# A graph network's attention loop: found tiles 8 and 7 in turn, gathers without pacing, stepped one-hot comparisons

## The chip, the cores and the metric

The kernel runs on one core of one Trainium2 chip. The metric is device time in microseconds, from one launch to its end. TensorE (PE; PEld is its loading of weights), VectorE (DVE), ScalarE (ACT), GpSimd (POOL) and SyncE (SP) each run their own list of instructions and meet at semaphores.

## The reference

Two layers of a graph network on 12,500 nodes with 32 features and 400,000 edges, sorted by destination. The first layer computes messages from edge attributes and source rows and sums them by destination, then normalizes. The second, the attention layer, is what the change is about:

```python
def _L1_gnn_ref(h, attn_w, src, dst):
    s_src = h @ attn_w[:d]
    s_dst = h @ attn_w[d:]
    e = s_src[src] + s_dst[dst]
    e = jnp.where(e >= 0, e, LEAKY_SLOPE * e)
    m = jax.ops.segment_max(e, dst, num_segments=N)
    ex = jnp.exp(e - m[dst])
    denom = jax.ops.segment_sum(ex, dst, num_segments=N)
    alpha = ex / denom[dst]
    out = jax.ops.segment_sum(h[src] * alpha[:, None], dst, num_segments=N)
    return out
...
x = _layernorm(x + _L0_gnn_ref(x, edge_index, edge_attr_4, edge_attr_8, 12500, ...), axis=-1)
x = _layernorm(x + _L1_gnn_ref(x, L1_gnn_attn_w, src, dst), axis=-1)
```

## The kernel before

Each of 128 partitions holds 3125 consecutive edges. The attention stage takes them in 125 blocks of 25 tiles; a tile is one edge of every partition, 128 edges. Two blocks make a pair (62 pairs, and one block behind them), and `k`, 0 or 1, says which of two buffers a block uses. For each edge the stage needs the source's row of 33 numbers (32 features and a score) from a table of nodes. It gets these rows in two ways.

*Gathered tiles.* GpSimd issues one indirect DMA for each of the first 17 tiles of a block (`gather_block`, line 507; the helper's line is 475). It writes into `ring[:, k, t, :]`. It waits at a block's start until the block two back has used its half of `ring` (`ring_used`), and ahead of tiles 4, 8 and 12 until TensorE has found a number of tiles of the block (`PACE, LAG = 4, 2`).

*Found tiles.* The last 8 tiles (`PT`) are looked up by matmuls. The table lies in SBUF as 7 groups of 14 rows per partition, as a high and a low part. VectorE makes one-hot matrices (`one_hot`, line 1243): it compares the row `qb[k]`, which holds for each edge the number of its slot, with a group's slot numbers, once for each of 7 groups (line 1250). A block's 8 tiles lie in two chunks of 4 (`CHUNKS`), 512 columns each, with one buffer `hot(c)` per chunk. TensorE multiplies each tile's one-hot matrix with the 14 parts of the table (`find_rows`, line 651, matmuls at line 660) into one PSUM bank per tile (`found[i]`: six in `tpw`, two in `hid`). VectorE then multiplies the result with a mask (line 1265) and sums over the 14 rows (line 1273) into `ring`; this is `pick`, line 1254. A block's first comparisons for the next block come behind tile 3's sum, the second ones at the end of `pick`.

`softmax_block` (line 1279) then waits until the block's gathers have landed (`ring_in[k]`) and all its tiles are summed (`picked_ready`), and does the scores (line 1284), the running maximum, the products with the weights (line 1307) and the scans (line 1320); ScalarE does the exponentials and copies the result out. SyncE loads the next slots and indices (`next_block`) and stores the result (`store_block`).

On VectorE the order is written out: `pick` of a block with the next block's comparisons in it, `softmax_block` of the block, and so on.

A few lines outside the loop are named below. Lines 906 and 907 split `x_stage` into a high part (a cast) and a low part (a subtraction): the source is read as 32 rows of 14 elements with a step of 32 words, the output is contiguous. Lines 1226 and 1227 do the same to the table, with 33 rows of 14 and a step of 33 words. Line 1139 copies 131 numbers to every 24th word of `keep`. Line 887 adds a constant to contiguous numbers.

Of the kernel before, what the change touches and what calls it, by code (L numbers as in the profile page):

```python
# [5 lines left out]
ALU = mybir.AluOpType  # L6
# [7 lines left out]
P = 128  # L14
# [30 lines left out]
BLOCKS = T // BT  # L45
PAIRS = BLOCKS // 2
# [2 lines left out]
BJ = NJ // NBATCH  # L49
SJ = 512 // D  # L50
PT = 8
PA = GT * MUL * 3 * MUL
GT1 = BT - PT
PC = PT * P
BC = BJ * TW
CHUNKS = ((0, (PT + 1) // 2), ((PT + 1) // 2, PT))
SPLITS = 2
ROUND = 12582912.0
assert PT == 8 and NBATCH * BJ == NJ and BC <= 512 and BC % 2 == 0
TPAD = (ITERS + 1) * SLOTS * GT  # L60
# [10 lines left out]
assert XROWS * 2 >= ITERS + 3 and BX % 2 == 0 and BX <= 512 and FIRST_FOUND == 2  # L71
BLOCK_STEPS = 6
PART = 6
PACE, LAG = 4, 2
BIG = 1.0e30
EPS = 1e-5

# [1 line left out]
def build(nc, x, x_wide, x_t, src, src_pe, src_rows, src_pex, src_rowsx, dst, dst_firsts, dst_edges, sh, radial_t, w1, b1, w2, b2, w3, b3, w_self,  # L79
# [17 lines left out]
    with ExitStack() as ctx:  # L97
# [19 lines left out]
        slot_of = bases[:, 1 + BJ:1 + BJ + NBATCH]  # L117
# [29 lines left out]
        filled = big[:, 2 * T:3 * T]  # L147
        qb = [big[:, 3 * T + i * PC:3 * T + (i + 1) * PC] for i in range(2)]
        assert 3 * T + 2 * PC <= TPAD * 4
# [120 lines left out]
        def hot(c):  # L270
            first_tile, end_tile = CHUNKS[c]
            return hot_f[:, NBATCH * P * first_tile:NBATCH * P * end_tile].rearrange("p (g e) -> p g e", g=NBATCH)
# [48 lines left out]
        ring_in = [sem(f"ring_in{i}") for i in range(2)]  # L321
# [4 lines left out]
        found_ready, found_used = sem("found_ready"), sem("found_used")  # L326
        mask_ready, picked_ready = sem("mask_ready"), sem("picked_ready")
# [5 lines left out]
        def rows_until(it):  # L333
            if isinstance(it, int) and it == 0:
                return 16 * HALF_TILES
            return it * (16 * (HALF_TILES - 1)) + 16 * (HALF_TILES + 1)

        block = ctx.enter_context(nc.Block())

        @block.sync  # L340
        def _(sp):
# [99 lines left out]
            def next_block(b, pair, k):  # L441
                sp.wait_ge(hot_ready[1], b + 1)
                sp.dma_start(qb[k], qrows[bass.ds(b + 2, 1), :].to_broadcast([P, PC])).then_inc(qb_in[k], 16)
                sp.wait_ge(ring_in[k], pair * (16 * GT1) + 16 * GT1)
                sp.dma_start(idx1[:, k, :], src[:, bass.ds(b * BT + 2 * BT, BT)]).then_inc(idx1_in[k], 16)

            def store_block(b, k):
# [25 lines left out]
        def _(pool):  # L473
# [33 lines left out]
            def gather_block(b, pair, k):  # L507
                pool.wait_ge(ring_used, b + 1)
                pool.wait_ge(idx1_in[k], pair * 16 + 16)
                pool.nop(nofuse=True)  # L510
                for t in range(GT1):
                    if t % PACE == 0 and t < GT1 - 1:
                        pool.wait_ge(found_ready, b * PT + PT + t // PACE * 2 - LAG)
                        pool.nop(nofuse=True)
                    gather(ring[:, k, t, :], table[:, :], idx1[:, k, t:t + 1]).then_inc(ring_in[k], 16)

            def patch(scan, width, layer):
# [55 lines left out]
        def _(pe):  # L573
# [69 lines left out]
            for j in range(NJ):  # L643
                n, at = j // SJ, j % SJ
# [3 lines left out]
                if at == SJ - 1 or j == NJ - 1:  # L648
                    mm.then_inc(self_ready, 1)

            def find_rows(b):

                for c, (first_tile, end_tile) in enumerate(CHUNKS):
                    pe.wait_ge(hot_ready[c], b + 1)
                    for i in range(first_tile, end_tile):
                        pe.wait_ge(found_used, b * PT + i + 1)
                        at = (i - first_tile) * P
                        for g in range(NBATCH):
                            for s in range(SPLITS):
                                mm = pe.matmul(found[i][:, 0:BC], hot(c)[:, g, at:at + P], split(s, g),  # L660
                                               start=g == 0 and s == 0, stop=g == NBATCH - 1 and s == SPLITS - 1)
                        mm.then_inc(found_ready, 1)
# [1 line left out]
            pe.wait_ge(splits_ready, NBATCH)  # L664
            turn(hid[0:1, 1, 0:P], filled[:, T - 1:T], P)
            turn(hid[:, 1, 0:1], cr[2][0:1, :], 1)
            with pe.Fori(0, BLOCKS) as b:
                find_rows(b)
            turn(hid[0:TW, 1, 0:P], ends[:, 0, :], P)
            turn(hid[0:TW, 1, P:2 * P], ends[:, 1, :], P)  # L670
            turn(hid[:, 1, 0:TW], cr[5][:, :], TW)
# [167 lines left out]
        def _(dve):  # L839
# [400 lines left out]
            link(dve.memset(run[:, 0, 0, SW - 1:SW], -BIG))  # L1240
            dve.sem_inc(row0_ready, 1)

            def one_hot(b, n, k, c):

                first_tile, end_tile = CHUNKS[c]
                if c == 0:
                    dve.wait_ge(qb_in[k], n * 16 + 16)
                dve.wait_ge(found_ready, b * PT + end_tile)
                for g in range(NBATCH):
                    ins = dve.tensor_scalar(hot(c)[:, g, :], qb[k][:, first_tile * P:end_tile * P],  # L1250
                                            slot_of[:, g:g + 1], None, ALU.is_equal)
                ins.then_inc(hot_ready[c], 1)

            def pick(b, n, k):

                edges = bass.ds(b * PT, PT)
                dve.tensor_tensor(mask[:, k, :, :], amod[:, edges].unsqueeze(2).to_broadcast([P, PT, BJ]),
                                  iota.unsqueeze(1).to_broadcast([P, PT, BJ]), ALU.is_equal).then_inc(mask_ready, 1)
                dve.wait_ge(mask_ready, b + 1)

                def keep_one(i):
                    dve.wait_ge(found_ready, b * PT + PT + i + 1)
                    if i > 1:
                        dve.wait_ge(picked_ready, b * PT + i - 1)
                    dve.tensor_tensor(picked[i % 2], found[i][:, 0:BC].rearrange("p (w a) -> p w a", a=BJ),  # L1265
                                      mask[:, k, i:i + 1, :].to_broadcast([P, TW, BJ]), ALU.mult).then_inc(found_used, 1)

                keep_one(0)
                for i in range(PT):
                    if i + 1 < PT:  # L1270
                        keep_one(i + 1)
                    dve.wait_ge(found_used, b * PT + PT + i + 1)
                    dve.tensor_reduce(ring[:, k, GT1 + i, :], picked[i % 2], AX, ALU.add).then_inc(picked_ready, 1)  # L1273
                    if i + 1 == CHUNKS[0][1]:
                        one_hot(b + 1, n + k, 1 - k, 0)
                one_hot(b + 1, n + k, 1 - k, 1)

            def softmax_block(b, pair, k):
                n = b * BLOCK_STEPS
                edges = bass.ds(b * BT, BT)  # L1280
                top = run[:, k, :, SW - 1]
                dve.wait_ge(ring_in[k], pair * (16 * GT1) + 16 * GT1)
                dve.wait_ge(picked_ready, b * PT + PT)
                dve.tensor_tensor(score[:, 0, :], ring[:, k, :, D], filled[:, edges], ALU.add)\
                   .then_inc(block_step, 1)
                dve.wait_ge(block_step, n + 1)
# [19 lines left out]
                for f in range(0, D, MUL):  # L1306
                    ins = dve.tensor_tensor(acc[:, f:f + MUL, :].rearrange("p f t -> p t f"),
                                            acc[:, D, :].unsqueeze(2).to_broadcast([P, BT, MUL]),
                                            ring[:, k, :, f:f + MUL], ALU.mult)
# [8 lines left out]
                for f in range(0, TW, PART):  # L1318
                    part = slice(f * BT, min(f + PART, TW) * BT)
                    ins = dve.tensor_tensor_scan(got_f[k][:, part], decay_f[:, part], acc_f[:, part], 0.0,  # L1320
                                                 ALU.mult, ALU.add)
                ins.then_inc(scanned1, 1)

            for c in range(2):
                one_hot(0, 0, 0, c)
            with dve.Fori(0, PAIRS) as pair:
                for k in range(2):
                    pick(pair * 2 + k, pair, k)
# [126 lines left out]
```

## Time and profile before

| | us |
|---|---|
| median of 3 runs | 7274.72 (7274.11 to 7276.74) |
| the profiled execution | 7278.96 |
| its span, first to last instruction | 7277.2 |

| engine | busy us | share of the span |
|---|---|---|
| PE | 6275.7 | 86% |
| DVE | 6504.4 | 89% |
| ACT | 2816.4 | 39% |
| POOL | 5341.0 | 73% |

The shares mix three stages: the first layer up to some 4000 us, a short passage, the attention loop from about 4150 to 7110 us, and a tail. The loop is read by itself below. Matmuls are pipelined, so the mean of one is longer than the distance between two; the distance is read from their count in a stretch. In a row by line the numbers behind the bar are busy us, mean ns of one instruction, and idle us of the engine ahead of them; in a timeline the bracket is the idle time before an instruction and what ended it, and a row with x7 merges seven.

### The profile page before, as it was taken

Reading aid. Unit: us, or ns where it says so; the run is one execution under the profiler, and the core shown is the slowest. Engines: PE = TensorE matmul, PEld = TensorE weight load, DVE = VectorE, ACT = ScalarE, POOL = GpSimd, SP = SyncE. Lnnn points to the kernel's source line nnn. Section 1 sums busy time; section 2 is a strip of 40 time slices with the busy share of each in tenths; the row PEclk is TensorE's granted clock in tenths of the full one; section 3 lists DMA queues with packets and bytes.
Section 4 is the critical chain, followed back from the end, with each engine's and each line's share of the span. In section 5 each row is a group of like instructions: output and inputs, shape, how many; then the busy total and the mean of one; then the engine's idle time right before and its main releaser. Section 6 shows DMA issues by size and latency. Waiting matters only on the chain.

```text
span 7277.2 us, 93450 instructions
## 1 busy us (share of the span) xinstructions
PE 6275.7 (86%) x26126; PEld 5016.5 (69%) x26126; DVE 6504.4 (89%) x11130; ACT 2816.4 (39%) x4982; POOL 5341.0 (73%) x5400
## 2 busy tenths in 40 slices
PE   7888888888888888888882199999999999999990
PEld 5666666665666666665652188888888888888880
DVE  8999999999999999999995288888888888888883
ACT  5666666666666666655550011111111111111110
POOL 7777777777777777777775677777777777777775
PEclk8999999999999999999995599999999999999995
DMA  2222222222222222211112022222222222222221
GB/s 73 49 50 54 50 50 50 54 50 50 49 50 54 51 50 50 48 42 41 41 44 55 16 55 52 53 55 55 50 55 55 50 55 55 52 52 55 55 50 24
DMA packets 318657, 363.23 MB, mean 50 GB/s; under 512 B 157446, under 2 KB 259510, under 8 KB 317962
## 3 DMA queue, kind: packets, MB, share of 16 engines
q0 software_dynamic: 175840, 136.07, 11.9%
q1 hardware_dynamic: 142794, 226.94, 9.2%
q14 instruction: 18, 0.15, 0.0%
q8 instruction: 5, 0.08, 0.0%
HBM read 251.38 MB, written 111.20 MB: 50 GB/s over the span
## 4 chain that ended last, share of the span: by engine, by line
PE 41%; DVE 34%; issue 15%; POOL 8%; DMA 1%; DVEq 0%; ACT 0%; POOLq 0%; SPq 0%; ACTq 0%
PE tpw L660 30%; PE hid L660 10%; DVE prod L963 8%; DVE prod L954 6%; POOL early L475 4%; POOL msgs L475 3%; DVE early L975 2%; DVE early L981 2%; DVE red L981 2%; DVE red L975 2%; DVE early L1062 2%; DVE msgs L1024 2%; POOL starts L479 1%; DVE bprod L936 1%; DVE tmp L987 1%
## 5 line engine op out<-in xcount | busy, mean ns | idle before, releaser
L475 POOL DMA_INDIRECT early<-in_x_wide,idx x2870 | 2777.5, 968 | 915.7 <-issue 812.5
L475 POOL DMA_INDIRECT prod<-table,idx x2125 | 2166.1, 1019 | 813.9 <-issue 651.0
L660 PE MATMUL tpw<-highs,hot 128*128 128x462 f32 x5250 | 1967.5, 375 | 11.6 <-DVE hot L1250 11.6
L660 PE MATMUL tpw<-lows,hot 128*128 128x462 f32 x5250 | 1952.4, 372 | 0.0
L591 PE MATMUL tpw<-w3s,early 128*128 128x256 f32 x6252 | 1726.4, 433 | 241.9 <-DVE prod L963 241.5
L591 PEld LDWEIGHTS tpw<-w3s,early 128*128 128x128 f32 x6252 | 1301.7, 215 | 752.4 <-DVE prod L963 395.1
L660 PEld LDWEIGHTS tpw<-highs,hot 128*128 128x128 f32 x5250 | 991.9, 189 | 141.2 <-issue 11.7
L660 PEld LDWEIGHTS tpw<-lows,hot 128*128 128x128 f32 x5250 | 986.2, 188 | 110.2
L816 ACT ACTIVATE big<-diff 128x25 f32<-128x25 f32 x125 | 28.3, 226 | 2212.7 <-DVE diff L1303 2212.7
L683 ACT ACTIVATE early<-hid,b2s 64x384 f32<-64x384 f32 x1042 | 600.7, 576 | 704.7 <-PE hid L581 697.0
L601 PE MATMUL hid<-x_highs,hotx 128*128 128x448 f32 x1792 | 700.9, 391 | 69.8 <-DVE pickedx L1054 66.0
L601 PE MATMUL hid<-x_lows,hotx 128*128 128x448 f32 x1792 | 728.2, 406 | 0.0
L1250 DVE TENSOR_SCALAR hot<-big,bases 128x512 fp32r<-128x512 f32 x1764 | 723.1, 482 | 0.2 <-DVE prod L1240 0.2
L954 DVE TENSOR_TENSOR prod<-tpw,early 128x1152 f32<-128x1152 f32 x521 | 701.5, 1346 | 0.2 <-issue 0.2
L577 PE MATMUL hid<-early,w1s 16*128 16x384 f32 x1044 | 492.3, 552 | 242.0 <-DMA early<-in_radial_t 221.6
L963 DVE TENSOR_TENSOR prod<-tpw,hv 128x1152 f32<-128x1152 f32 x521 | 699.5, 1343 | 0.0
L660 PE MATMUL hid<-highs,hot 128*128 128x462 f32 x1750 | 655.2, 374 | 0.0
L660 PE MATMUL hid<-lows,hot 128*128 128x462 f32 x1750 | 650.2, 372 | 0.0
L1273 DVE TENSOR_REDUCE prod<-prod 128x33 f32<-128x462 f32 x1000 | 613.5, 624 | 0.0
L1265 DVE TENSOR_TENSOR prod<-tpw,mask 128x462 f32<-128x462 f32 x750 | 467.0, 636 | 39.1 <-PE tpw L660 10.9
L601 PEld LDWEIGHTS hid<-x_highs,hotx 128*128 128x128 f32 x1792 | 338.7, 189 | 219.6 <-issue 100.5
L708 ACT ACTIVATE hotx<-nearx,bases 128x256 fp32r<-128x256 f32 x903 | 458.8, 508 | 29.5
(186 smaller groups left out, 7985.0 us busy)
## 6 DMA issues: line engine op xcount, KB each, us to landing
big<-qrows SPq DMA_DIRECT2D x126, 512.0 KB, 4.6
scan<-prod SPq DMA_DIRECT2D x125, 425.0 KB, 2.5
scan<-sums SPq DMA_DIRECT2D x130, 384.0 KB, 2.4
early<-in_x_wide,idx POOLq DMA_INDIRECT x2870
prod<-table,idx POOLq DMA_INDIRECT x2125, 2.4
qbx<-qx SPq DMA_DIRECT2D x131, 128.0 KB, 3.1
early<-in_radial_t SPq DMA_DIRECT2D x262, 48.0 KB
sh<-in_sh SPq DMA_DIRECT2D x131, 48.0 KB
```

The costliest lines, as they stand in the source:

```text
L475: return pool.indirect_dma_start(out=dest, out_offset=None, in_=source, in_offset=bass.IndirectOffsetOnAxis(ap=index, axis=0))
L577: pe.matmul(hid[:, 0, 0:HC], w1s[:, :], rad[:, k, :], start=True, stop=True).then_inc(layers_done, 1)
L591: mm = pe.matmul(tpw_v(b)[:, t, :], hid2[:, b, at:at + P], w3s[:, :], start=True, stop=True)
L601: mm = pe.matmul(hid[:, 1, 0:BX], hotx[m][:, g, h * P:(h + 1) * P], x_split(s, g), start=g == 0 and s == 0, stop=g == NBATCH - 1 and s == ...
L660: mm = pe.matmul(found[i][:, 0:BC], hot(c)[:, g, at:at + P], split(s, g), start=g == 0 and s == 0, stop=g == NBATCH - 1 and s == SPLITS - 1)
L683: ins = act.activation(hid2[0:HR, b, half * HC:(half + 1) * HC], hid[units, 0, 0:HC], ACT.Silu, bias=b2s[units, :])
L708: ins = act.activation(hotx[m][:, g, :], nearx[(m + g) % 2][:, :], ACT.Relu, scale=-2.0, bias=one)
L954: dve.tensor_tensor(prod_a[b].rearrange("p (t w u) -> p t w u", t=GT, w=MUL), w[:, :, 0:3 * MUL * MUL].rearrange("p t (w u) -> p t w u", w ...
L963: dve.tensor_tensor(prod_b[b].rearrange("p (t i w u) -> p t i w u", t=GT, i=3, w=MUL), w[:, :, 3 * MUL * MUL:].rearrange("p t (w u) -> p t ...
L1250: ins = dve.tensor_scalar(hot(c)[:, g, :], qb[k][:, first_tile * P:end_tile * P], slot_of[:, g:g + 1], None, ALU.is_equal)
L1265: dve.tensor_tensor(picked[i % 2], found[i][:, 0:BC].rearrange("p (w a) -> p w a", a=BJ), mask[:, k, i:i + 1, :].to_broadcast([P, TW, BJ]) ...
L1273: dve.tensor_reduce(ring[:, k, GT1 + i, :], picked[i % 2], AX, ALU.add).then_inc(picked_ready, 1)
```

## The change

Blocks with k = 0 keep 8 found tiles of 25; blocks with k = 1 find 7 and gather 18. The waits of GpSimd inside a block go, and the constants with them; the one at its start stays. The comparison goes over the same columns in another order: its operands are written as 128 edges by 4 (or 3) tiles, so that from one element to the next the step is 128 columns, on the input and on the output. The counts of found tiles that the engines wait for follow from the new numbers, and TensorE's loop goes over pairs.

```diff
 PT = 8
+SKIP = (0, 1)
 GT1 = BT - PT
 PC = PT * P
+GATHERED = tuple(GT1 + n for n in SKIP)
+FOUND_IN_PAIR = 2 * PT - sum(SKIP)
...
-PACE, LAG = 4, 2
...
+        def found_until(pair, k, i):
+
+            return pair * FOUND_IN_PAIR + (PT + k * (PT - SKIP[0]) + i - SKIP[k])
...
             def next_block(b, pair, k):
...
-                sp.wait_ge(ring_in[k], pair * (16 * GT1) + 16 * GT1)
+                sp.wait_ge(ring_in[k], pair * (16 * GATHERED[k]) + 16 * GATHERED[k])
...
                 pool.wait_ge(ring_used, b + 1)
                 pool.wait_ge(idx1_in[k], pair * 16 + 16)
                 pool.nop(nofuse=True)
-                for t in range(GT1):
-                    if t % PACE == 0 and t < GT1 - 1:
-                        pool.wait_ge(found_ready, b * PT + PT + t // PACE * 2 - LAG)
-                        pool.nop(nofuse=True)
+                for t in range(GATHERED[k]):
                     gather(ring[:, k, t, :], table[:, :], idx1[:, k, t:t + 1]).then_inc(ring_in[k], 16)
...
-            def find_rows(b):
+            def find_rows(b, pair, k):
...
-                    for i in range(first_tile, end_tile):
-                        pe.wait_ge(found_used, b * PT + i + 1)
+                    for i in range(max(first_tile, SKIP[k]), end_tile):
+                        pe.wait_ge(found_used, pair * FOUND_IN_PAIR + (1 + k * PT + i))
...
-            with pe.Fori(0, BLOCKS) as b:
-                find_rows(b)
+            with pe.Fori(0, PAIRS) as pair:
+                for k in range(2):
+                    find_rows(pair * 2 + k, pair, k)
+            find_rows(BLOCKS - 1, PAIRS, 0)
...
-            def one_hot(b, n, k, c):
+            def one_hot(found_before, n, k, c):
 
                 first_tile, end_tile = CHUNKS[c]
+                start_tile = max(first_tile, SKIP[k])
                 if c == 0:
                     dve.wait_ge(qb_in[k], n * 16 + 16)
-                dve.wait_ge(found_ready, b * PT + end_tile)
+                dve.wait_ge(found_ready, found_before)
                 for g in range(NBATCH):
-                    ins = dve.tensor_scalar(hot(c)[:, g, :], qb[k][:, first_tile * P:end_tile * P],
-                                            slot_of[:, g:g + 1], None, ALU.is_equal)
+                    ins = dve.tensor_scalar(
+                        hot(c)[:, g, (start_tile - first_tile) * P:].rearrange("p (t e) -> p e t", e=P),
+                        qb[k][:, start_tile * P:end_tile * P].rearrange("p (t e) -> p e t", e=P),
+                        slot_of[:, g:g + 1], None, ALU.is_equal)
                 ins.then_inc(hot_ready[c], 1)
 
             def pick(b, n, k):
 
+                tiles = range(SKIP[k], PT)
...
-                keep_one(0)
-                for i in range(PT):
+                keep_one(SKIP[k])
+                for i in tiles:
                     if i + 1 < PT:
                         keep_one(i + 1)
...
             def softmax_block(b, pair, k):
...
-                dve.wait_ge(ring_in[k], pair * (16 * GT1) + 16 * GT1)
-                dve.wait_ge(picked_ready, b * PT + PT)
+                dve.wait_ge(ring_in[k], pair * (16 * GATHERED[k]) + 16 * GATHERED[k])
+                dve.wait_ge(picked_ready, found_until(pair, k, 0))
```

## Rows read from the trace of the kernel before

**Rows 1.** Stretches of the span: length, busy time of PE, PEld, DVE, ACT, POOL, PEclk, DMA.

```profile
0.00:4000.00 4000.00, 3317.65 (x12120) 2379.34 (x12120) 3886.02 (x4859) 2361.48 (x4408) 2980.10 (x3079) 0.91 0.21 50
...
5000.00:6000.00 1000.00, 1000.00 (x4742) 891.92 (x4742) 860.65 (x2070) 151.90 (x189) 731.84 (x720) 1.00 0.22 53
...
7110.00:7277.00 167.00, 1.06 (x4) 0.47 (x4) 51.06 (x133) 6.30 (x15) 100.02 (x100) 0.50 0.11 23
```

**Rows 2.** Who waited for whom, 5000 to 6000 us: total, times, longest us.

```profile
DVE prod L1265 <- PE hid L660: 103.7, 86, 1.8
POOL prod L475 <- issue: 220.6, 656, 0.7
POOL prod L475 <- PE tpw L660: 47.7, 64, 1.1
```

**Rows 3.** Gathers and comparisons by line, 5000 to 6000 us; last row ns min/median/max.

```profile
L475 POOL DMA_INDIRECT prod<-table,idx x720 | 731.8, 1016 | 268.3 <-issue 220.6 <-PE tpw L660 47.7
...
L1250 DVE TENSOR_SCALAR hot<-big,bases 128x512 fp32r<-128x512 f32 x593 | 243.2, 482 | 0.0
...
L475 POOL DMA_INDIRECT prod<-table,idx x720: 938/945/1286, 5000.1 to 5999.0; - x180
```

**Rows 4.** VectorE's timeline in one block: start us, us, instruction, [idle before <-releaser].

```profile
5514.68 0.64 DVE L1265 TENSOR_TENSOR prod<-tpw,mask 128x462 f32<-128x462 f32 x1
...
5515.89 0.64 DVE L1265 TENSOR_TENSOR prod<-tpw,mask 128x462 f32<-128x462 f32 x1
...
5518.20 2.86 DVE L1250 TENSOR_SCALAR hot<-big,bases 128x512 fp32r<-128x512 f32 x7
...
5531.93 1.95 DVE L1307 TENSOR_TENSOR big<-big,prod 128x200 f32<-128x200 f32 x4 [0.29 <-ACT big L816]
```

**Rows 5.** GpSimd's timeline in the same block.

```profile
5514.63 0.94 POOL L475 DMA_INDIRECT prod<-table,idx  x1 [0.94 <-PE tpw L660]
...
5518.37 1.22 POOL L475 DMA_INDIRECT prod<-table,idx  x1 [0.30 <-issue]
...
5519.90 1.28 POOL L475 DMA_INDIRECT prod<-table,idx  x1 [0.31 <-PE tpw L660]
...
5521.48 0.95 POOL L475 DMA_INDIRECT prod<-table,idx  x1 [0.30 <-issue]
...
5532.35 1.26 POOL L475 DMA_INDIRECT prod<-table,idx  x1 [0.68 <-issue]
```

**Rows 6.** VectorE by line and shape, whole span: stepped casts, and flat ones.

```profile
L1226 DVE CAST highs<-sums 128x462 fp32r<-128x462 f32 x7 | 6.9, 984 | 1.0
...
L907 DVE TENSOR_TENSOR x_lows<-x_stage,x_highs 128x448 fp32r<-128x448 f32 x7 | 6.5, 929 | 0.2
...
L906 DVE CAST x_highs<-x_stage 128x448 fp32r<-128x448 f32 x7 | 3.8, 536 | 0.0
...
L887 DVE TENSOR_SCALAR prod<-prod 128x1000 f32<-128x1000 f32 x1 | 0.7, 681 | 0.0
...
L887 DVE TENSOR_SCALAR prod<-prod 67x512 f32<-67x512 f32 x1 | 0.4, 424 | 0.0
...
L1139 DVE COPY keep<-enter 128x131 f32<-128x131 f32 x1 | 0.3, 328 | 0.0
```

**Rows 7.** VectorE's timeline: two stepped casts ahead of the loop.

```profile
40.01 0.55 DVE L906 CAST x_highs<-x_stage 128x448 fp32r<-128x448 f32 x1
...
3933.96 0.98 DVE L1226 CAST highs<-sums 128x462 fp32r<-128x462 f32 x1
```

**Rows 8.** GpSimd's timeline: the gathers that begin inside these two casts.

```profile
40.27 1.11 POOL L475 DMA_INDIRECT early<-in_x_wide,idx  x1 [0.30 <-issue]
...
3934.27 0.94 POOL L475 DMA_INDIRECT msgs<-scan,end_i  x1 [0.30 <-issue]
```

More of the change, by code:

```diff
@@ L1261, in keep_one @@
                 def keep_one(i):
-                    dve.wait_ge(found_ready, b * PT + PT + i + 1)
-                    if i > 1:
-                        dve.wait_ge(picked_ready, b * PT + i - 1)
+                    dve.wait_ge(found_ready, found_until(n, k, i + 1))
+                    if i > SKIP[k] + 1:
+                        dve.wait_ge(picked_ready, found_until(n, k, i - 1 - PT))
                     dve.tensor_tensor(picked[i % 2], found[i][:, 0:BC].rearrange("p (w a) -> p w a", a=BJ),
                                       mask[:, k, i:i + 1, :].to_broadcast([P, TW, BJ]), ALU.mult).then_inc(found_used, 1)
-                keep_one(0)
-                for i in range(PT):
+                keep_one(SKIP[k])
+                for i in tiles:
                     if i + 1 < PT:
                         keep_one(i + 1)
-                    dve.wait_ge(found_used, b * PT + PT + i + 1)
+                    dve.wait_ge(found_used, found_until(n, k, i + 1))
                     dve.tensor_reduce(ring[:, k, GT1 + i, :], picked[i % 2], AX, ALU.add).then_inc(picked_ready, 1)
                     if i + 1 == CHUNKS[0][1]:
-                        one_hot(b + 1, n + k, 1 - k, 0)
-                one_hot(b + 1, n + k, 1 - k, 1)
+                        one_hot(found_until(n, k, i + 1), n + k, 1 - k, 0)
+                one_hot(found_until(n, k, PT), n + k, 1 - k, 1)
             def softmax_block(b, pair, k):
@@ L1324, in _ @@
             for c in range(2):
-                one_hot(0, 0, 0, c)
+                one_hot(PT, 0, 0, c)
             with dve.Fori(0, PAIRS) as pair:
```

## Prediction

> **What bounds the kernel now.** I first read the stretches of the span [rows 1]. The edit touches only the loop of the attention stage: the first 4000 us and the tail have other code. Between 5000 and 6000 us TensorE is busy for all 1000 us, at the full granted clock, with 4742 matmuls. A block has 112 (8 found tiles, 7 groups, 2 halves), so a block takes 112 x 1000/4742 = 23.62 us and a pair of blocks 47.24 us. The 1000 us hold 42.3 blocks.
>
> Next the waits of the same stretch [rows 2], to see how far behind TensorE the others are. VectorE waits 103.7 us for found tiles, 2.45 us a block, so its own chain needs 21.17 us a block. GpSimd's idle time is 220.6 + 47.7 us. Its ordinary gap between two gathers is 0.30 us [rows 5]; the 64 gathers put down to TensorE have such a gap too, so 47.7 - 64 x 0.30 = 28.5 us are real waits, 0.67 us a block. **GpSimd therefore needs 22.95 us of each 23.62: it is the nearest follower, only 3% behind.** That is the first thing to see.
>
> The second is why GpSimd is so slow. A gather lasts 0.945 us in the median but 1.016 on average [rows 3]. The timelines show where the difference comes from [rows 4, 5]: seven one-hot comparisons run from 5518.20 to 5521.06; the gathers that begin in them, at 5518.37 and 5519.90, last 1.22 and 1.28 us, the one after them 0.95. The gather at 5532.35 (1.26) begins inside the products of L1307. So a gather that begins during certain VectorE instructions waits for the end of the running one. Per pair that is 34 x (1.016 - 0.945) = 2.41 us; about 0.33 us a block belongs to L1307 and its neighbours, so the comparisons cost GpSimd 2.41 - 0.67 = 1.74 us a pair.
>
> **The change part by part.** There are 62 pairs; the 125th block stays at 8 tiles. All prices are per pair.
>
> *One found tile fewer.* TensorE loses 14 matmuls, 14 x 0.211 = 2.95 us, and would need 44.29 us. VectorE loses a product and a reduction, one step of 5515.89 - 5514.68 = 1.21 us [rows 4]: 42.34 - 1.21 = 41.1 us. GpSimd gains a gather, 0.945 + 0.30 = 1.25 us: 2 x 22.95 + 1.25 = 47.15 us. The gain on the engine that sets the pace is thus given to the engine that follows it: with comparisons as they are, a pair would go from 47.24 to 47.15 us. The added gather is one more transfer of 128 rows a pair; the DMA engines are busy for 0.22 of the time [rows 1], so I price it at nothing, and at 1.25 us of issue if it weren't.
>
> *Waits inside a block gone.* Only the waits that really stop GpSimd are worth anything, the 0.67 us a block already taken out; at the other paced gathers the gap is the usual 0.30. What remains is the wait at a block's start (gap 0.68 at 5532.35), also in the 22.95. Without the waits GpSimd may run up to two blocks ahead, but an engine with 47 us of work in a 47 us pair builds no lead. No new wait is added. When GpSimd is late, VectorE stops ahead of the scores (L1284); the next block's products and comparisons stand behind it, and TensorE waits for these.
>
> *TensorE's loop over pairs, the counts of found tiles.* The same waits with other numbers. TensorE shows no idle time at a block's turn now, so I price the longer loop at nothing; a gap of, say, 0.3 us would hide under GpSimd.
>
> *The stepped comparisons.* 21 of 28 a pair handle 512 columns, 7 now 384. Flat ones start every (2.86 - 0.48)/6 = 0.397 us [rows 3, 4]. The trace has no comparison that steps on both sides. Its price comes from casts [rows 6]. Flat, a column costs (681 - 424)/(1000 - 512) = 0.527 ns, with 154 ns fixed. The cast L906 steps 32 words on its source: (536 - 154)/448 = 0.853 ns a column. The tensor-tensor form of the same layout, L907, takes 929, so L906 still moves two columns at a time. L1139 steps 24 words on its output: (328 - 154)/131 = 1.33 ns. L1226 (33 outer rows, against 32) takes 984 for 462 columns, 1.80 ns: one column at a time. I take L906: same output type, an even outer count (128 here), a power of two as step. Then 512 columns take 0.397 + 512 x 0.000326 = 0.564 us and 384 take 0.397 - 128 x 0.000527 + 384 x 0.000326 = 0.455. VectorE gets 21 x 0.167 + 7 x 0.058 = 3.9 us more: 45.0 us, still covered by GpSimd's 47. The ends: unchanged price, 41 us; L1139's price (0.808 and 0.638), 41.1 + 10.3 = 51.4 us; L1226's (1.05 and 0.82), 57.7 us.
>
> Does the step free GpSimd? The early timelines say no for the two-column form: a gather that begins at 40.27 inside the L906 at 40.01 lasts 1.11 us; one that begins at 3934.27 inside the L1226 of 0.98 us lasts 0.94 [rows 7, 8]. So either the comparison stays fast and shuts GpSimd out, now longer, or it frees GpSimd and is dear. The Trainium skill, "VectorE: DVE Perf Modes", section "What auto-detection actually checks", ties the two-port mode to even outer counts in SBUF and not to the step; by it the stepped comparison (128) keeps the mode, as the L906 row also has it.
>
> What a longer hold costs: with phases unknown, a gather waits half a comparison. In 7 x 0.564 = 3.95 us fit 3.95/(1.247 + 0.282) = 2.6 gathers, 0.73 us; three such groups 2.19; the short group 3.19/(1.247 + 0.228) x 0.228 = 0.49. Together 2.7 us instead of 1.74: GpSimd needs 47.15 + 0.95 = 48.1 us. No wait at all would be 45.4 us; L1139's price gives 5.1 us of waiting, 50.5 us, below VectorE's 51.4.
>
> **Sum.** TensorE 44.3, VectorE 45.0, GpSimd 48.1 us: the pair goes from 47.24 to 48.1, 62 x 0.88 = 55 us more. The profiled execution (7278.96 us, span 7277.2) would become 7334; the median of the runs, 4.2 us below it, 7329.
>
> **The rivals.**
>
> 1. *As summed, GpSimd late.* 47.5 to 49.4 us, up to +135 us. Chance 0.42.
> 2. *In step.* A gather cycle is 1.247 us. If a comparison takes at least 0.623 us, two of them fill a cycle and each gather begins just as one ends; GpSimd falls to about 47.2 and VectorE rises to 41.1 + 21 x 0.226 + 7 x 0.10 = 46.6. Within 10 us of before: 7275. For it: it lies between L906 and L1139; against: phases must hold. The skill's "Vector Engine (DVE) Microarchitecture Reference", section 5.2, has 1.98 against 1.054 ns a column when every stream hops; that would be 0.63 us. Chance 0.15.
> 3. *The other side: the step does free GpSimd while the comparison stays below 0.61 us.* It decides as soon as the comparisons cost GpSimd less than 1.8 us a pair. Then GpSimd needs 45.4 and VectorE 45.0 to 46.1: 62 x 1.5 = 93 us less, 7180 (7160 to 7210). For it: no row steps on both sides, so how the port is shared then isn't shown; against: L906 with its 1.11 us gather. Chance 0.23.
> 4. *Dear comparisons.* L1139's price: VectorE 51.4, +258 us, 7533 (chance 0.06); L1226's: 57.7, +650 us (0.04).
> 5. *The step costs and frees nothing:* 47.15, 7269. Chance 0.06.
> 6. *Both costs vanish and TensorE stays the bound:* 44.29, -183 us, 7092. Against: the added gather alone exceeds it. Chance 0.04.
>
> **How the numbers follow.** The likeliest is the first, 7329. The range takes in it, the second, the fifth and most of the third: 7170 to 7430; outside lie the fourth, the sixth and edges, about 0.2. About 0.2% (15 us) is what a measurement can tell from no change. Faster: the third, the sixth, and edges of the first and second, 0.32. Same: most of the second, the fifth, an edge of the first, 0.19. Slower: the rest of the first, and the fourth, 0.49.
>
> **What would show it.** Right: L1250 at about 0.65 us on average for 512 columns (now 0.48), gathers at about 1.04, GpSimd without gaps over 0.7 us, VectorE waiting at L1284 for gathered rows, TensorE idle some 3.8 us a pair ahead of L660. Wrong: gathers at 0.95 (third rival), L1250 near 1 us (fourth), TensorE never idle (sixth). TensorE's clock was 0.91 where it was busy for 3318 of 4000 us [rows 1]; should it fall in the loop too, the 3.8 us of idle time cover a slowdown to 0.92 of full speed.

## The result, and the profile after

The changed kernel takes **7823.24 us** (median of 4 runs, 7804.68 to 7848.74) against 7275.0 us for the kernel before (4 runs): a ratio of 1.0756 with a 95% interval of 1.073 to 1.0782, 548 us slower. The forecast was 7329 us, its range ended at 7430. The sign was right, the size wrong by ten times (+548 us against +54). The profiled execution is the longest of the four (7848.74 us, span 7846.9).

The code has moved by a few lines: gathers are at L481, comparisons at L1256, TensorE's matmuls at L663, the scores at L1293. First the same stretch of the loop as in [rows 1], columns as there:

```profile
5000.00:6000.00 1000.00, 851.36 (x3706) 744.97 (x3705) 811.75 (x1702) 126.36 (x158) 810.98 (x621) 0.91 0.19 46
```

Before, TensorE was never idle. Now it is idle for 149 us of 1000, and GpSimd issues 621 gathers where it issued 720. A pair has 35 gathers, so it takes 35 x 1000/621 = 56.4 us instead of 47.24. Over 62 pairs the 9.12 us make 565 us, nearly the whole difference between the two profiled executions (570 us).

Who waits for whom in this stretch, as in [rows 2]:

```profile
POOL prod L481 <- issue: 189.3, 621, 0.3
DVE score L1293 <- DMA prod<-table,idx: 153.4, 35, 6.7
PE tpw L663 <- DVE hot L1256: 148.6, 36, 7.3
```

Read from below: TensorE waits for comparisons, 4.1 us a block; VectorE, which makes these, waits at the scores for gathered rows, 4.4 us a block; and GpSimd, which gathers them, never waits for anything: 189.3 us are the usual 0.3 us ahead of each gather. GpSimd sets the pace. What it spends its time on is in the lines by form, and the minimum, median and maximum (ns) of its gathers, as in [rows 3]:

```profile
L481 POOL DMA_INDIRECT prod<-table,idx x621 | 811.1, 1306 | 189.3 <-issue 189.3
...
L1256 DVE TENSOR_SCALAR hot<-big,bases 128x512 fp32r<-128x512 f32 x374 | 256.2, 803 | 0.0
...
L1256 DVE TENSOR_SCALAR hot<-big,bases 128x384 fp32r<-128x384 f32 x126 | 56.5, 615 | 0.0
...
L481 POOL DMA_INDIRECT prod<-table,idx x621: 940/945/4982, 4999.9 to 5998.5; - x156
```

The median gather is what it was, 945 ns. The mean has gone from 1016 to 1306 ns, and the longest from 1286 to 4982 ns. The delay thus sits in a few very long gathers (51 of the 621 take 3 us or more), and the timelines of one pair show where these are (VectorE first, then GpSimd; as in [rows 4, 5]):

```profile
5511.08 3.13 DVE L1256 TENSOR_SCALAR hot<-big,bases 128x384 fp32r<-128x384 f32 x7
...
5518.08 4.86 DVE L1256 TENSOR_SCALAR hot<-big,bases 128x512 fp32r<-128x512 f32 x7
5527.17 0.21 DVE L1293 TENSOR_TENSOR score<-prod,big 128x25 f32<-128x25 f32 x1 [4.23 <-DMA prod<-table,idx]
...
5537.76 4.55 DVE L1256 TENSOR_SCALAR hot<-big,bases 128x512 fp32r<-128x512 f32 x7
...
5546.39 4.92 DVE L1256 TENSOR_SCALAR hot<-big,bases 128x512 fp32r<-128x512 f32 x7
```

```profile
5511.34 3.00 POOL L481 DMA_INDIRECT prod<-table,idx  x1 [0.30 <-issue]
...
5517.13 0.94 POOL L481 DMA_INDIRECT prod<-table,idx  x1 [0.31 <-issue]
5518.38 4.69 POOL L481 DMA_INDIRECT prod<-table,idx  x1 [0.30 <-issue]
5523.37 0.94 POOL L481 DMA_INDIRECT prod<-table,idx  x1 [0.30 <-issue]
...
5538.43 1.44 POOL L481 DMA_INDIRECT prod<-table,idx  x1 [0.30 <-issue]
5540.17 2.26 POOL L481 DMA_INDIRECT prod<-table,idx  x1 [0.30 <-issue]
...
5546.48 4.95 POOL L481 DMA_INDIRECT prod<-table,idx  x1 [0.30 <-issue]
```

Take the group of seven comparisons from 5518.08 to 5522.94. The gather that begins in the first of them, at 5518.38, ends at 5523.07. Less its own 0.945 us it got going at 5522.13, and the seventh comparison began at about 5518.08 + 6 x 0.677 = 5522.14. **It did not wait for the end of the running comparison but through nearly the whole group.** Before, gathers at the same place took 1.22 and 1.28 us [rows 5]. The group at 5537.76 is a milder case, with one gather let in between.

From a group's length the distance from one comparison to the next follows: (4.86 - 0.80)/6 = 0.677 us for 512 columns, where it was 0.397, and (3.13 - 0.615)/6 = 0.42 us for 384. On average over the stretch a group of 512 takes 7 x 256.2/374 = 4.80 us, which makes the distance 0.665 us.

TensorE's clock shows its idle time as well. Two stretches of 5 us, in and behind one wait for comparisons of the group at 5537.76 (columns as above):

```profile
5535.00:5540.00 5.00, 1.78 (x9) 1.25 (x7) 4.79 (x9) 0.12 (x1) 3.95 (x4) 0.96 0.62 184
5540.00:5545.00 5.00, 2.56 (x7) 2.25 (x8) 4.79 (x9) 0.00 (x0) 4.15 (x3) 0.50 0.14 32
```

TensorE stands idle for 5.66 us (3.22 and 2.44 us of the two stretches). In the second of them the granted clock is at the lower of its two levels (0.50, that is 1.2 GHz), also when the matmuls begin again at 5542.44; from 5550 to 5555 us it is back at 1.00. Such stretches make the mean 0.91 in the loop where it was 1.00. This lengthens TensorE's part, but GpSimd, which sets the pace, doesn't wait for TensorE.

### The profile page after: what moved, and what is told of

The parts are those of the page before. It is cut to its first block, busy times and chain, and to the rows that moved or that the text cites. A ratio compares the mean times of both kernels' runs of the same rounds, so it can differ in the third digit from the quotient of the medians.

```text
span 7846.9 us, 90337 instructions
## 1 busy us (share of the span) xinstructions
PE 6307.0 (80%) x25258; PEld 5001.7 (64%) x25258; DVE 6816.7 (87%) x11006; ACT 2814.8 (36%) x4982; POOL 6064.2 (77%) x5462
## 4 chain that ended last, share of the span: by engine, by line
POOL 57%; issue 25%; DVE 15%; DMA 1%; PE 1%; POOLq 0%; ACT 0%; DVEq 0%; SPq 0%; ACTq 0%
POOL prod L481 35%; POOL early L481 17%; DVE prod L968 4%; DVE prod L959 3%; POOL msgs L481 2%; POOL starts L485 1%; DVE early L980 1%; DVE early L986 1%; DVE red L986 1%; POOL dst_row L481 1%; DVE red L980 1%; DVE msgs L1029 1%; DVE early L1067 1%; DVE bprod L941 1%; DVE tmp L992 0%
## 5 line engine op out<-in xcount | busy, mean ns | idle before, releaser
L481 POOL DMA_INDIRECT early<-in_x_wide,idx x2870 | 2775.7, 967 | 916.5 <-issue 815.4
L481 POOL DMA_INDIRECT prod<-table,idx x2187 | 2894.4, 1323 | 666.4 <-issue 665.8
L663 PE MATMUL tpw<-highs,hot 128*128 128x462 f32 x4816 | 1943.4, 404 | 528.0 <-DVE hot L1256 527.9
L594 PE MATMUL tpw<-w3s,early 128*128 128x256 f32 x6252 | 1717.1, 431 | 256.5 <-DVE prod L968 256.2
L663 PE MATMUL tpw<-lows,hot 128*128 128x462 f32 x4816 | 1907.5, 396 | 0.0
L663 PEld LDWEIGHTS tpw<-highs,hot 128*128 128x128 f32 x4816 | 995.6, 207 | 704.2 <-issue 568.4
L1256 DVE TENSOR_SCALAR hot<-big,bases 128x512 fp32r<-128x512 f32 x1764 | 1103.2, 755 | 0.2 <-DVE prod L1245 0.2
L663 PEld LDWEIGHTS tpw<-lows,hot 128*128 128x128 f32 x4816 | 990.6, 206 | 116.2
L663 PE MATMUL hid<-highs,hot 128*128 128x462 f32 x1750 | 655.2, 374 | 0.0
L663 PE MATMUL hid<-lows,hot 128*128 128x462 f32 x1750 | 650.1, 372 | 0.0
L1282 DVE TENSOR_REDUCE prod<-prod 128x33 f32<-128x462 f32 x938 | 576.0, 625 | 0.0
L1293 DVE TENSOR_TENSOR score<-prod,big 128x25 f32<-128x25 f32 x125 | 26.4, 211 | 544.2 <-DMA prod<-table,idx 544.2
```

The costliest lines, as they stand in the source:

```text
L481: return pool.indirect_dma_start(out=dest, out_offset=None, in_=source, in_offset=bass.IndirectOffsetOnAxis(ap=index, axis=0))
L594: mm = pe.matmul(tpw_v(b)[:, t, :], hid2[:, b, at:at + P], w3s[:, :], start=True, stop=True)
L1256: ins = dve.tensor_scalar(hot(c)[:, g, (start_tile - first_tile) * P:].rearrange("p (t e) -> p e t", e=P), qb[k][:, start_tile * P:end_til ...
```

## The experiments

The theory that this trace suggests: the step is the whole loss, since stepped comparisons that stand behind each other shut a gather out for the group. The rivals: the loss comes from the other two parts (8 and 7 tiles, no pacing), or from the comparison's own length or price. Medians below are of four runs where no other number is given; the time of a pair is its number of gathers times 1000 us over their count between 5000 and 6000 us.

**1. The change without the step.**

```diff
-                        hot(c)[:, g, (start_tile - first_tile) * P:].rearrange("p (t e) -> p e t", e=P),
-                        qb[k][:, start_tile * P:end_tile * P].rearrange("p (t e) -> p e t", e=P),
+                        hot(c)[:, g, (start_tile - first_tile) * P:],
+                        qb[k][:, start_tile * P:end_tile * P],
```

> The changed kernel with contiguous comparisons again; 8 and 7 tiles and the missing waits stay. Theory A (stepped comparisons follow each other so closely that a gather that begins in them gets the port only when the last has begun): gathers back to about 1.02 us, none above 1.4, GpSimd needs 47.15 us a pair, time within 20 us of before (7255 to 7290). Theory B (the 18th gather and the missing pacing cost the time): gathers stay above 1.2 us on average, time above 7700.

Measured: 7192.43 us against 7276.52, ratio 0.9884 (0.9869 to 0.9899): 84 us *faster* than before. The loss is gone with the step, and more than that. The stretch, the gathers and the waits of this kernel, then one group of its comparisons with the two gathers in it:

```profile
5000.00:6000.00 1000.00, 971.41 (x4556) 853.74 (x4555) 851.83 (x2080) 157.82 (x195) 769.00 (x759) 1.00 0.25 55
```

```profile
L481 POOL DMA_INDIRECT prod<-table,idx x759 | 769.8, 1014 | 231.3 <-issue 231.3
```

```profile
DVE score L1293 <- DMA prod<-table,idx: 105.3, 43, 3.9
...
PE tpw L663 <- DVE hot L1256: 28.3, 38, 1.3
```

```profile
5500.11 2.86 DVE L1256 TENSOR_SCALAR hot<-big,bases 128x512 fp32r<-128x512 f32 x7
```

```profile
5500.34 1.16 POOL L481 DMA_INDIRECT prod<-table,idx  x1 [0.30 <-issue]
5501.81 1.28 POOL L481 DMA_INDIRECT prod<-table,idx  x1 [0.30 <-issue]
```

GpSimd sets the pace here too: it has no gap over 0.3 us, and VectorE waits for it. But a pair takes 35 x (1.014 + 0.305) = 46.1 us, not the 47.15 of the forecast. That is where the expectation, within 20 us of before, failed: the 22.95 us a block in which GpSimd was counted as at work held waits at the block's start (the gap of 0.68 us in [rows 5]), and these vanish when GpSimd is the late one. (47.24 - 46.1) x 62 = 71 us; the rest comes from the loop's first part: between 4200 and 5000 us TensorE does 3720 matmuls, 75 more than at this pace, worth 16 us. There it is busy without a gap until 4400 us, and idle as often as later only from 4600 us on.

**2. The step alone, in the kernel before.**

```diff
-                    ins = dve.tensor_scalar(hot(c)[:, g, :], qb[k][:, first_tile * P:end_tile * P],
-                                            slot_of[:, g:g + 1], None, ALU.is_equal)
+                    ins = dve.tensor_scalar(
+                        hot(c)[:, g, :].rearrange("p (t e) -> p e t", e=P),
+                        qb[k][:, first_tile * P:end_tile * P].rearrange("p (t e) -> p e t", e=P),
+                        slot_of[:, g:g + 1], None, ALU.is_equal)
```

> The kernel before with the stepped comparisons alone; 8 tiles in every block and GpSimd's waits stay. Theory A: gathers of 3 to 5 us in the comparisons, about 1.3 us on average, time 7700 to 7950. Theory B: within 30 us of before.

Measured: 7829.05 us, ratio 1.0762 (1.0746 to 1.0779), +552 us. This one edit makes all of the loss.

```profile
L475 POOL DMA_INDIRECT prod<-table,idx x609 | 819.3, 1345 | 185.6 <-issue 177.1 <-PE tpw L660 7.3 <-PE hid L660 1.2
```

34 gathers, at 609 in 1000 us, make 55.8 us a pair. It also says why the gain of experiment 1 does not show beside the step: with GpSimd the late engine, a tile moved from TensorE to GpSimd is no help.

**3. The pacing alone, taken out of the kernel before.**

```diff
                 for t in range(GT1):
-                    if t % PACE == 0 and t < GT1 - 1:
-                        pool.wait_ge(found_ready, b * PT + PT + t // PACE * 2 - LAG)
-                        pool.nop(nofuse=True)
```

> The kernel before without GpSimd's waits inside a block; 8 tiles and contiguous comparisons stay. Theory A: GpSimd's own need of 22.95 us a block stays under TensorE's 23.62, within 15 us of before. Theory B (pacing keeps gathers away from the comparisons): gathers above 1.1 us on average and a time above 7300.

Measured: 7276.04 us (11 runs), ratio 0.9999 (0.999 to 1.0008). Nothing.

```profile
L475 POOL DMA_INDIRECT prod<-table,idx x721 | 746.8, 1036 | 255.3 <-issue 212.8 <-DVE big L1304 42.5
```

The edit takes out four waits a block: the kernel before has one ahead of tile 0 too, behind that for `ring_used`. The 47.7 us in which gathers waited for found tiles [rows 2] are now 42.5 us at the block's start, for the products that free `ring`. TensorE sets the pace, never idle here either, and GpSimd waits in one place or the other.

**4. The change, each stepped comparison waiting for the one ahead.** A semaphore that the one ahead raises at its end.

```diff
                 for g in range(NBATCH):
+                    if g:
+                        ins.then_inc(hot_step, 1)
+                        dve.wait_ge(hot_step, call * (NBATCH - 1) + g)
                     ins = dve.tensor_scalar(
```

> The changed kernel, but each stepped comparison waits for the end of the one ahead of it. Theory A: between two of them a waiting gather gets in, none lasts above 1.9 us, the mean is about 1.1; VectorE pays for the waits and, at 0.80 us a comparison of 512 columns and 0.61 of 384, needs about 51 us a pair: 7430 to 7600, faster than the changed kernel although it does more. Theory C (a stepped access slows GpSimd's own access, whatever the order): gathers of 3 to 5 us remain and the time is at least 7800.

Measured: 7589.23 us, ratio 1.043 (1.0414 to 1.0446), 234 us faster than the change although VectorE has more to do. A group and the four gathers in it, the gathers' minimum, median and maximum, and the stretch:

```profile
5503.01 5.67 DVE L1260 TENSOR_SCALAR hot<-big,bases 128x512 fp32r<-128x512 f32 x7
```

```profile
5503.30 1.47 POOL L482 DMA_INDIRECT prod<-table,idx  x1 [0.30 <-issue]
5505.07 1.31 POOL L482 DMA_INDIRECT prod<-table,idx  x1 [0.30 <-issue]
5506.69 1.30 POOL L482 DMA_INDIRECT prod<-table,idx  x1 [0.30 <-issue]
5508.29 1.16 POOL L482 DMA_INDIRECT prod<-table,idx  x1 [0.30 <-issue]
```

```profile
L482 POOL DMA_INDIRECT prod<-table,idx x671: 940/1007/1490, 5000.5 to 5999.2; - x168
```

```profile
5000.00:6000.00 1000.00, 899.37 (x4025) 783.47 (x4024) 945.92 (x1842) 139.81 (x173) 740.71 (x671) 0.95 0.22 49
```

Comparisons of the same 0.80 us now let a gather in after each; none is longer than 1.49 us. So it is the standing in a row that shuts gathers out, not the single stepped comparison. The kernel is still slow because VectorE is now the bound (946 of 1000 us busy): comparisons start every 0.81 to 0.88 us instead of 0.397 (0.69 for 384 columns), and with some 0.43 and 0.29 us more for each, 41.1 + 21 x 0.43 + 7 x 0.29 = 52.2 us a pair, which is 35 x 1000/671 = 52.2.

**5 and 6. The step on one side only.** In 5 the output is contiguous, in 6 the input.

```diff
-                        hot(c)[:, g, (start_tile - first_tile) * P:].rearrange("p (t e) -> p e t", e=P),
+                        hot(c)[:, g, (start_tile - first_tile) * P:],
                         qb[k][:, start_tile * P:end_tile * P].rearrange("p (t e) -> p e t", e=P),
```

> The changed kernel with the step on the comparison's input alone; the output is written contiguously (so the one-hot columns stand in another order and the found rows are other ones; the work is the same). Theory A1 (the stepped output makes the comparisons close ranks: each lasts longer than the distance to the next): gathers wait at most for the end of one comparison (0.56 us by the cast L906 of before), none above 1.6, GpSimd about 46.9 us a pair, 7220 to 7320. Theory A2 (the stepped input does it): gathers of 3 to 5 us, 7600 or more.

> The changed kernel with the step on the comparison's output alone; the input is read contiguously (other one-hot columns again, same work). Theory A1: gathers of 3 to 5 us as with both steps, 7700 to 7850. Theory A2: gathers below 1.7 us, 7200 to 7350.

Measured: 7602.0 us with the step on the input (ratio 1.0442, 1.0424 to 1.0459), 7792.33 with the step on the output (1.0712, 1.0694 to 1.073). Gathers of the first, then of the second, and a group of the second with the gather in it:

```profile
L481 POOL DMA_INDIRECT prod<-table,idx x654: 940/946/4932, 4999.5 to 6000.0; - x164
```

```profile
L481 POOL DMA_INDIRECT prod<-table,idx x629: 940/945/4275, 4999.5 to 5998.8; - x158
```

```profile
5522.84 4.25 DVE L1256 TENSOR_SCALAR hot<-big,bases 128x512 fp32r<-128x512 f32 x7
```

```profile
5523.00 4.22 POOL L481 DMA_INDIRECT prod<-table,idx  x1 [0.30 <-issue]
```

In both kernels the one-hot columns stand in another order than the edges, so other rows are found; the instructions and their sizes stay. Either side alone is enough for gathers that wait out a group of 512 columns, so neither is *the* cause. The step on the output is the worse one although its comparisons of 512 columns are the faster: they start every 0.57 us on average ((4.25 - 0.774)/6 = 0.58 in this group), those with the step on the input every 0.67. At 384 columns it is the other way round: with the step on the input they start every 0.35 us, near the 0.33 of contiguous ones in experiment 1, and in none of 18 such groups does a gather take more than 1.85 us.

**7. Pairs of adjacent columns ahead of each step**, on both sides.

```diff
-                        hot(c)[:, g, (start_tile - first_tile) * P:].rearrange("p (t e) -> p e t", e=P),
-                        qb[k][:, start_tile * P:end_tile * P].rearrange("p (t e) -> p e t", e=P),
+                        hot(c)[:, g, (start_tile - first_tile) * P:].rearrange("p (t e u) -> p e t u", e=P // 2, u=2),
+                        qb[k][:, start_tile * P:end_tile * P].rearrange("p (t e u) -> p e t u", e=P // 2, u=2),
```

> The changed kernel, but both sides of a comparison take two adjacent columns before each step of 128. The Trainium skill, Vector Engine (DVE) Microarchitecture Reference, section 5.2, lets runs of two adjacent words stream at the full rate. Theory A3 (what shuts GpSimd out is the slowness of stepped elements): comparisons start every 0.40 us as contiguous ones do, gathers below 1.4 us, time as the contiguous 8 and 7 version, 7180 to 7210. Theory A4 (any non-contiguous order does it): gathers of 2 us and more, above 7400.

Measured: 7369.61 us, ratio 1.0133 (1.0116 to 1.015), between the two expectations. Comparisons of 512 columns start every 0.54 us on average (groups of 3.75 to 4.04 us, 0.63 each), and most gathers get in:

```profile
L481 POOL DMA_INDIRECT prod<-table,idx x716: 940/946/2953, 4999.5 to 5999.1; - x179
```

Of these 716 gathers, 29 take over 1.5 us.

**8. Contiguous comparisons, one block in four with 7 found tiles.** A version meant to beat both: experiment 1 left TensorE idle for 29 of 1000 us behind GpSimd, so less is moved to GpSimd. The loops go over four blocks.

```diff
-SKIP = (0, 1)
+SKIP = (0, 0, 0, 1)
...
-                        hot(c)[:, g, (start_tile - first_tile) * P:].rearrange("p (t e) -> p e t", e=P),
-                        qb[k][:, start_tile * P:end_tile * P].rearrange("p (t e) -> p e t", e=P),
+                        hot(c)[:, g, (start_tile - first_tile) * P:],
+                        qb[k][:, start_tile * P:end_tile * P],
```

> Contiguous comparisons, no waits inside a block, and one block of four with 7 found tiles instead of one of two. Theory A: with gathers every 1.32 us on average, GpSimd needs 69 x 1.32 = 91 us for four blocks and TensorE 3 x 23.62 + 20.67 = 91.5, so the two balance at 45.8 us a pair, against 46.1 where every second block has 7: 7165 to 7195, at or below the 8 and 7 version. Rival (TensorE is held up by VectorE's late comparisons and not by GpSimd): no faster than 7200.

Measured: 7185.14 us, ratio 0.9874 (0.9857 to 0.989), 92 us faster than before and the fastest median of all; its interval overlaps that of experiment 1, so the two are not told apart. Its stretch:

```profile
5000.00:6000.00 1000.00, 1000.00 (x4742) 891.96 (x4741) 872.43 (x2121) 158.09 (x198) 769.73 (x755) 1.00 0.23 55
```

TensorE is the bound again, at 112 - 3.5 matmuls a block: 108.5 x 1000/4742 = 22.88 us instead of 23.62, over 125 blocks 92 us less.

**9. Each stepped comparison in two of 256 columns.** If a gather waits for the running instruction, shorter instructions help.

```diff
                 for g in range(NBATCH):
...
+                    for at in range(start_tile, end_tile, 2):
+                        tiles = slice(at * P, min(at + 2, end_tile) * P)
+                        columns = slice((at - first_tile) * P, (min(at + 2, end_tile) - first_tile) * P)
+                        ins = dve.tensor_scalar(
+                            hot(c)[:, g, columns].rearrange("p (t e) -> p e t", e=P),
+                            qb[k][:, tiles].rearrange("p (t e) -> p e t", e=P),
+                            slot_of[:, g:g + 1], None, ALU.is_equal)
```

> The changed kernel with each stepped comparison split into two of 256 columns (a short group has 256 and 128), still without waits between them. Theory L (a comparison longer than about half a microsecond shuts GpSimd out of the whole group): pieces of some 0.40 us let gathers in as contiguous comparisons of that length do, none above 1.5 us, VectorE needs about 52 us a pair, 7500 to 7600. Theory S (stepped elements do it at any length): gathers of 4 us and more, mean above 1.3 us, 7850 or more.

Measured: 7649.99 us, ratio 1.0513 (1.0496 to 1.0531), outside what either theory gave. A group, now of fourteen, and the gather in it:

```profile
5522.91 4.16 DVE L1259 TENSOR_SCALAR hot<-big,bases 128x256 fp32r<-128x256 f32 x14
```

```profile
5523.07 4.12 POOL L481 DMA_INDIRECT prod<-table,idx  x1 [0.30 <-issue]
```

The gather waits through fourteen instructions of 0.48 us as it did through seven of 0.80. So the length of one instruction is not what it waits for.

The short groups of this kernel give a contrast that the edit did not aim at. Their pieces have 256 and 128 columns in turn, and a piece of 128 is one tile, which has no step. Here gathers get in (the row merges both sizes):

```profile
5544.23 3.41 DVE L1259 TENSOR_SCALAR hot<-big,bases 128x256 fp32r<-128x256 f32 x14
```

```profile
5545.21 1.13 POOL L481 DMA_INDIRECT prod<-table,idx  x1 [0.30 <-issue]
5546.64 1.12 POOL L481 DMA_INDIRECT prod<-table,idx  x1 [0.30 <-issue]
```

Between 5000 and 6000 us none of the 19 short groups holds a gather of 1.9 us or more, but each of the 56 groups of 256 columns alone does. So a contiguous comparison after each stepped one is enough. Two likely reasons why the time is lower than the change's: the short groups, and the shorter long ones. Pieces of 256 columns start every (4.16 - 0.48)/13 = 0.283 us, two of them 0.57 where one comparison of 512 took 0.677, so a long group is 0.7 us shorter.

**10. A memset of one column between stepped comparisons, no wait.** Is any other instruction in between enough?

```diff
                 for g in range(NBATCH):
+                    if g:
+                        dve.memset(between[:, c * NBATCH + g:c * NBATCH + g + 1], 0.0)
                     ins = dve.tensor_scalar(
```

> The changed kernel with a memset of one column between two stepped comparisons, no wait. Theory Q (the next comparison, already queued on VectorE, goes ahead of the waiting gather; any instruction between that doesn't ask for the port lets it in): no gather above 1.9 us, VectorE about 50 us a pair, 7380 to 7500. Theory W (only a VectorE that has run empty lets GpSimd in): gathers of 3 to 5 us remain, 7800 or more.

Measured: 7453.2 us, ratio 1.0245 (1.0228 to 1.0262): a time that the first theory there allowed, and gathers that it did not.

```profile
5519.03 3.22 POOL L482 DMA_INDIRECT prod<-table,idx  x1 [0.30 <-issue]
...
5526.30 1.31 POOL L482 DMA_INDIRECT prod<-table,idx  x1 [0.30 <-issue]
5527.92 1.12 POOL L482 DMA_INDIRECT prod<-table,idx  x1 [0.30 <-issue]
5529.35 1.78 POOL L482 DMA_INDIRECT prod<-table,idx  x1 [0.30 <-issue]
```

The first of these gathers begins in the group at 5518.77 and takes 3.22 us; the three behind it begin in the next group, at 5526.02, and get in. Between 5000 and 5600 us, 16 of 418 gathers take 3 us or more, against none of 403 with the waits of experiment 4. So memsets help often but not always, and the size matters: the first of the two groups is a short one. Between 5000 and 6000 us, 17 of 20 groups of 384 columns hold a gather of 1.9 us or more, and 14 of 59 groups of 512.

**What stays open.** Why a stepped comparison right behind another keeps the gather out is not shown. One number goes with it in part: the overlap, that is how far a comparison reaches beyond the start of the next one (its mean duration less the mean distance of the starts). The table has it for the groups between 5000 and 6000 us, with the groups that hold a gather of 1.9 us or more:

| comparisons (experiment) | columns | overlap, us | groups with such a gather |
|---|---|---|---|
| each waits for the one ahead (4) | both | none | 0 of 76 |
| contiguous (1) | both | 0.08 | 0 of 86 |
| step on the input (5) | 384 | 0.09 | 0 of 18 |
| pairs of columns (7) | 512 | 0.09 | 17 of 62 |
| pairs of columns (7) | 384 | 0.09 | 11 of 20 |
| step on the input (5) | 512 | 0.10 | 55 of 57 |
| memsets between (10) | 512 | 0.13 | 14 of 59 |
| 256 and 128 in turn (9) | 384 | 0.13 | 0 of 19 |
| the change | 512 | 0.14 | 50 of 53 |
| the change | 384 | 0.19 | 16 of 18 |
| memsets between (10) | 384 | 0.19 | 17 of 20 |
| step on the output (6) | 384 | 0.19 | 15 of 18 |
| halves of 256 (9) | 512 | 0.20 | 56 of 56 |
| step on the output (6) | 512 | 0.21 | 53 of 53 |

At both ends the order is clear; between 0.09 and 0.14 it is not. And it is an order that the runs have, not a cause that they show: no run changed the overlap by itself.

## Why the prediction was wrong, step by step

*TensorE loses the bound to GpSimd, and the waits travel GpSimd, VectorE, TensorE.* It held. VectorE waits at the scores (now L1293) for gathered rows, TensorE waits ahead of its matmuls, and GpSimd has no gap over 0.3 us. This was the first rival, GpSimd late, and its mechanism is the one that took place; experiments 2 and 1 show it with and without the step.

*The step does not take the comparison out of its two-column form, and does not free GpSimd.* Nothing speaks against it: a comparison of 512 columns lasts 0.803 us, less than the 984 ns that L1226 took for 462 [rows 6], and gathers still wait. The time alone doesn't prove the form, as the products of L1265, a tensor-tensor over 462 columns without such a step, take 0.64 us [rows 4]. The Trainium skill, "VectorE: DVE Perf Modes", section "What auto-detection actually checks", ties the form to even outer counts and not to the step; at an outer count of 128 the trace agrees as far as it goes, with its 0.803 us and its gathers of up to 4.98 us. The third rival, a step that frees GpSimd, falls with it.

***"A gather waits half a comparison": the step that failed.*** It came from the contiguous comparisons, where every gather was let in after the running instruction [rows 4, 5], and from one stepped cast, with an instruction of another kind behind it (the subtraction of L907) [rows 7, 8]. Neither shows seven stepped instructions in a row. The term was 2.7 us a pair. Measured it is 35 x (1.306 - 0.945) = 12.6 us, less the 0.67 that the forecast leaves to other lines: 12 us, over four times as much. The 9.3 us that it lacks, less 1.05 for the start gaps below, are the 56.4 - 48.1 = 8.3 us a pair by which the sum missed. The Trainium skill, "SBUF — State Buffer", section "Who interferes with whom", says that whoever issues first has the shared port pair for the whole instruction and the other fully blocks. The contiguous comparisons agree (at most 1.300 us in experiment 1); with stepped ones behind each other the runs go beyond it, since a gather stayed shut out until about the start of the seventh (4.95 us), and there the measurement decides.

*The price of a stepped comparison.* Taken from L906 as 0.564 us, measured 0.665 on average (and 0.42 instead of 0.455 for 384 columns). VectorE's chain thus needs some 41.1 + 21 x 0.27 + 7 x 0.02 = 46.9 us a pair, not 45.0: even if GpSimd had been on time, VectorE by itself would have had hardly any room left below the old 47.24. It hid under GpSimd's 56.4.

*The second rival, in step.* Its condition, a comparison of at least 0.623 us, was met, and its result did not come: it took for granted that a gather gets in at the end of a comparison. The Trainium skill, "Vector Engine (DVE) Microarchitecture Reference", section 5.2, has 1.98 against 1.054 ns a column when all streams hop; the ratio here is 0.665 to 0.397, or 1.68 against 1.88. By the same section of the Trainium skill runs of two adjacent words keep the full rate; experiment 7 has 0.54 us against 0.397, and the measurement decides.

*GpSimd's 47.15 us for the 8 and 7 tiles alone.* Too high: 46.1 in experiment 1. Gaps that were waits were counted as work. This is why the part that was priced at -6 us is worth -84. It also makes the right sign of the forecast luck in part: with 46.1 in its place, the forecast's own 0.95 us for the longer hold would have given 47.05 us a pair, some 12 us faster than before.

*Waits inside the block at nothing.* Held: 0 us (experiment 3), and the wait moved to the block's start.

*The clock.* The forecast left open whether it falls in the loop. It did, to 0.91 on average. That it cost nothing is argued, not tested: GpSimd, which sets the pace, has no gap over 0.3 us.

## What to carry to other kernels

An access pattern on VectorE can cost another engine more than VectorE itself: the step cost VectorE 6 us a pair and GpSimd 10. When two engines contend, price the contention from a run of instructions as it will stand in the kernel, not from a single one, and look at the longest duration of the engine that is shut out beside its median. And when the bound moves to an engine, the gaps it had before are not part of its work: take them out, and see what waits for them.

## What the runs showed of the hardware beyond the expected

- Beside stepped comparisons behind each other an indirect gather took up to 4.98 us (the changed kernel, 5000 to 6000 us), 0.945 us of it its own, where the running one had at most 0.80 us left; a semaphore wait between them brought the longest down to 1.49 us.
- A contiguous comparison of 128 columns (0.26 us) after each stepped one of 256 let the gathers in, 0 of 19 groups against 56 of 56 without it (experiment 9).
- Two comparisons of 256 stepped columns (2 x 0.283 us) are faster than one of 512 (0.665 us).
- For 512 columns a step on the output alone (0.57 us) is cheaper than one on the input alone (0.67), and shuts GpSimd out the more; for 384 it is dearer (0.41 against 0.35).
- When TensorE began again after an idle stretch of 5.66 us, its granted clock was 0.50 (1.2 GHz), and it was back at 1.00 in the stretch from 5550 us on.
